# Graph attention on TensorE: the products behind V and the scores are cut anew, and two partial sums go through ScalarE and VectorE

## The edit

For a chunk of 128 input features, `left` multiplies `x_hi` by all four blocks of V (512 columns, high and low), and `x_lo` by blocks 0 to 2 (384 columns). `right` multiplies `x_lo` by block 3 and q (256 columns) and `x_hi` by the high and the low part of q (256 columns). There are two more pieces of sums: `x_lo` times block 3, and `x_hi` times the low part of q. ScalarE copies both to SBUF in one instruction (`copy_sums`); VectorE adds one to the scores before the mask and the other to block 3 of V (`add_v`) before V is split.

```diff
+        moving = sb("moving", [P, 2, CH, 12, P], F32R)
+        moving_hi, moving_lo = moving[:, 0, :, :, :], moving[:, 1, :, :, :]
...
+        side = sb("side", [P, 2, 2, P], F32)
+        alpha = side[:, :, 1, :]
...
-        V0, S0 = P, P + D
+        V0, W0, S0 = 0, D, D + P
...
             def left(E):
...
-                    for data, mov in ((x_hi, moving_hi), (x_hi, moving_lo), (x_lo, moving_hi)):
-                        mm = nc.tensor.matmul(vs_psum[:, E % 2, V0:V0 + LEFT], data[:, slot, i, E % PACK, :],
-                                              mov[:, i, 0:3, :], start=(n == 0), stop=(n == 3 * CH - 1))
+                    for data, mov, blocks in ((x_hi, moving_hi, CH), (x_hi, moving_lo, CH), (x_lo, moving_hi, CH - 1)):
+                        mm = nc.tensor.matmul(vs_psum[:, E % 2, V0:V0 + blocks * P], data[:, slot, i, E % PACK, :],
+                                              mov[:, i, 0:blocks, :], start=(n == 0), stop=(n == 3 * CH - 1),
+                                              skip_group_check=True)
...
             def right(E):
...
-                    for data, mov in ((x_hi, moving_hi), (x_hi, moving_lo), (x_lo, moving_hi)):
-                        mm = nc.tensor.matmul(vs_psum[:, E % 2, V0 + LEFT:S0 + P], data[:, slot, i, E % PACK, :],
-                                              mov[:, i, 3:q + 1:q - 3, :], start=(n == 0), stop=(n == 3 * CH - 1))
-                        n += 1
+                    nc.tensor.matmul(vs_psum[:, E % 2, W0:W0 + 2 * P], x_lo[:, slot, i, E % PACK, :],
+                                     moving_hi[:, i, 3:q + 1:q - 3, :], start=(n == 0), stop=(n == CH - 1),
+                                     skip_group_check=True)
+                    mm = nc.tensor.matmul(vs_psum[:, E % 2, S0:S0 + 2 * P], x_hi[:, slot, i, E % PACK, :],
+                                          moving[:, 0:2, i, q, :], start=False, stop=(n == CH - 1),
+                                          skip_group_check=True)
+                    n += 1
...
             # ScalarE
+            def copy_sums(E):
+                act.wait_ge(right_summed, E + 1)
+                sums = vs_psum[:, E % 2, W0:W0 + 3 * P].rearrange("p (k n) -> p k n", n=P)
+                nc.scalar.activation(side[:, E % 2, :, :], sums[:, 0:3:2, :], ACT.Copy).then_inc(sums_copied, 1)
             def split_v(E):
-                act.wait_ge(left_summed, E + 1)
-                act.wait_ge(right_summed, E + 1)
-                act.wait_ge(alpha_done, E + 1)
+                act.wait_ge(v_added, E + 1)
...
+                copy_sums(here[0])
                 split_v(here[0])
                 exponentials(here[0])
                 split_probs(here[0])
                 for e, E in enumerate(here[1:], 1):
+                    copy_sums(E)
                     if e >= 4:
                         normalise(here[e - 4])
                     exponentials(E)
...
             # VectorE
             def mask_scores(E):
...
-                dve.wait_ge(right_summed, E + 1)
+                dve.wait_ge(sums_copied, E + 1)
+                nc.vector.tensor_tensor(vs_psum[:, E % 2, S0:S0 + P], vs_psum[:, E % 2, S0:S0 + P], alpha[:, E % 2, :],
+                                        ALU.add).then_inc(scores_added, 1)
+                dve.wait_ge(scores_added, E + 1)
                 nc.vector.scalar_tensor_tensor(alpha[:, E % 2, :], vs_psum[:, E % 2, S0:S0 + P], 0.0,
...
+            def add_v(E):
+                dve.wait_ge(left_summed, E + 1)
+                last = vs_psum[:, E % 2, V0 + D - P:V0 + D]
+                nc.vector.tensor_tensor(last, last, side[:, E % 2, 0, :], ALU.add).then_inc(v_added, 1)
...
                 mask_scores(here[0])
+                add_v(here[0])
                 find_max(here[0])
                 split_v(here[0])
...
                 mask_scores(here[1])
                 find_max(here[1])
                 split_probs(here[0])
...
                 for e, E in enumerate(here[2:], 2):
...
                     split_probs(E)
+                    add_v(E)
                     mean_variance(here[e - 2])
                     split_v(E)
```

More of the change, by code:

```diff
@@ L90, in graph_attention_layernorm @@
         s_lo = sb("s_lo", [P, 4, 2, 2 * P], F32R)
-        moving_hi = sb("moving_hi", [P, CH, 12, P], F32R)
-        moving_lo = sb("moving_lo", [P, CH, 12, P], F32R)
+        moving = sb("moving", [P, 2, CH, 12, P], F32R)
+        moving_hi, moving_lo = moving[:, 0, :, :, :], moving[:, 1, :, :, :]
         x_hi = sb("x_hi", [P, 3, CH, PACK, P], F32R)
@@ L107, in graph_attention_layernorm @@
         v_lo = sb("v_lo", [P, 2, D], F32R)
-        alpha = sb("alpha", [P, 2, P], F32)
+        side = sb("side", [P, 2, 2, P], F32)
+        alpha = side[:, :, 1, :]
         probs_hi = sb("probs_hi", [P, 2, P], F32R)
@@ L193, in graph_attention_layernorm @@
         v_lo_done = sem("v_lo_done")
+        sums_copied = sem("sums_copied")
+        scores_added = sem("scores_added")
+        v_added = sem("v_added")
         alpha_done = sem("alpha_done")
@@ L970, in _ @@
                 split_probs(here[1])
+                add_v(here[1])
                 split_v(here[1])
@@ L1002, in _ @@
             statistics(tail[2])
+            add_v(tail[3])
             split_v(tail[3])
```

## What the kernel has to compute

```python
output = x @ weight
alpha  = (x @ wq) @ (x @ wk).T
alpha  = maximum(alpha, 0) * (adj != 0)
alpha  = softmax(alpha, axis=1)
y      = layernorm(x + alpha @ output)
```

## Baseline

| | before |
|---|---|
| time, median of 3 | 877.16 us (876.15 to 877.74) |
| profiled execution, its own time | 876.3 us |
| its span | 874.2 us |
| TensorE busy | 863.0 us (99%), 4,900 matmuls |
| VectorE busy | 607.1 us (69%) |
| ScalarE busy | 496.2 us (57%) |
| GpSimd busy | 649.2 us (74%) |
| share of TensorE in the chain that ended last | 93% |
| granted clock of TensorE, as a share of full speed | 0.997 |
| ScalarE, PSUM to SBUF, 128 x 256 float32 (L544) | 372 ns each |
| ScalarE, PSUM to SBUF, 128 x 512 float32 (L544) | 588 ns each |

### One profiled run, no edit

One profiled execution on the slowest core, in us unless ns is written; L12 is line 12 of the kernel. 1 busy time (PEld: TensorE's weight loads), 2 busy tenths in 40 slices (PEclk: granted clock), 3 DMA queues, 4 the chain that ended last, 5 costly groups with the idle time before them and its releaser, 6 DMA issues.

```text
span 874.2 us, 13887 instructions
## 1 busy us (share of the span) xinstructions
PE 863.0 (99%) x4900; PEld 786.8 (90%) x4900; DVE 607.1 (69%) x1591; ACT 496.2 (57%) x947; POOL 649.2 (74%) x480
## 2 busy tenths in 40 slices
PE   9999999999999999999999999999999999999996
PEld 6978999898998989989898998989989899998996
DVE  5866767767676776767668576776767667677676
ACT  5744655647465564655646465564655546566453
POOL 4979787788778787787878778787787887867531
PEclk9999999999999999999999999999999999999998
DMA  8241624426253361624426253361524516344141
GB/s 323 69 151 49 211 94 125 150 82 208 73 169 97 109 205 49 198 78 130 173 72 213 79 157 109 104 210 49 184 82 127 186 60 197 106 132 133 42 140 49
DMA packets 46869, 113.10 MB, mean 129 GB/s; under 512 B 5200, under 2 KB 5200, under 8 KB 42576
## 3 DMA queue, kind: packets, MB, share of 16 engines
q1 hardware_dynamic: 46800, 112.22, 39.5%
HBM read 78.64 MB, written 33.55 MB: 128 GB/s over the span
## 4 chain that ended last, share of the span: by engine, by line
PE 93%; POOL 5%; DMA 1%; ACT 1%; DVE 1%; issue 0%; POOLq 0%; SPq 0%
PE vs_psum L451 29%; PE vs_psum L467 20%; PE vs_psum L442 18%; PE q_psum L442 14%; PE out_psum L484 3%; PE out_psum L479 3%; PE out_psum L487 3%; POOL t_sum L693 1%; POOL t_lo L698 1%; POOL moving_lo L704 1%; POOL s_lo L709 1%; DMA xT_raw<-xT 1%; POOL x_lo L667 1%; PE q_psum L364 0%; PE out_psum L364 0%; PE out_psum L482 0%
## 5 line engine op out<-in xcount | busy, mean ns | idle before, releaser
L667 POOL TENSOR_TENSOR x_lo<-xT_raw,x_hi 128x1024 fp32r<-128x1024 f32 x61 | 145.8, 2401 | 83.0 <-ACT x_hi L528 62.2
L572 ACT ACTIVATE x_rows<-x_rows,shift,rstd 128x512 f32<-128x512 f32 x127 | 103.7, 817 | 129.2 <-DVE shift L886 129.2
L698 POOL TENSOR_TENSOR t_lo<-t_sum,t_hi 128x1024 fp32r<-128x1024 f32 x62 | 148.6, 2408 | 37.5 <-ACT t_hi L536 37.5
L451 PE MATMUL vs_psum<-moving_hi,x_hi 128*128 128x384 f32 x512 | 171.7, 335 | 0.0
L451 PE MATMUL vs_psum<-moving_lo,x_hi 128*128 128x384 f32 x512 | 171.5, 335 | 0.0
L451 PE MATMUL vs_psum<-moving_hi,x_lo 128*128 128x384 f32 x512 | 171.4, 335 | 0.0
L704 POOL TENSOR_TENSOR moving_lo<-tmp,moving_hi 128x512 fp32r<-128x512 f32 (+1 forms) x96 | 119.4, 1264 | 38.5 <-ACT moving_hi L549 38.5
L467 PE MATMUL vs_psum<-moving_hi,x_hi 128*128 128x256 f32 x512 | 143.8, 281 | 1.7 <-POOL moving_lo L704 1.7
L467 PE MATMUL vs_psum<-moving_hi,x_lo 128*128 128x256 f32 x512 | 144.4, 282 | 0.0
L467 PE MATMUL vs_psum<-moving_lo,x_hi 128*128 128x256 f32 x512 | 144.3, 282 | 0.0
L549 ACT ACTIVATE moving_hi<-tmp 128x512 fp32r<-128x512 f32 (+1 forms) x128 | 77.5, 609 | 73.1 <-DVE tmp L794 72.7
(11 more groups left out here) (120 smaller groups left out, 1988.2 us busy)
## 6 DMA issues: line engine op xcount, KB each, us to landing
xT_raw<-xT SPq DMA_DIRECT2D x32, 1024.0 KB, 5.3
x_rows<-rows SPq DMA_DIRECT2D x128, 256.0 KB, 3.7
y_rows<-x_rows SPq DMA_DIRECT2D x128, 256.0 KB, 2.9
adj<-adjT SPq DMA_DIRECT2D x32, 256.0 KB, 4.3
wqk_raw<-wqkT SPq DMA_DIRECT2D x4, 512.0 KB, 5.2
w_raw<-w SPq DMA_DIRECT2D x1, 1024.0 KB, 12.1
```

What stands on the lines that cost most here:

```text
L451: mm = nc.tensor.matmul(vs_psum[:, E % 2, V0:V0 + LEFT], data[:, slot, i, E % PACK, :], mov[:, i, 0:3, :], start=(n == 0), stop=(n == 3 * ...
L572: nc.scalar.activation(x_rows[:, E % RING, :], x_rows[:, E % RING, :], ACT.Identity, bias=shift[:, c:c + 1], scale=rstd[:, c:c + 1]).then_ ...
L667: nc.gpsimd.tensor_tensor(x_lo[:, g % 3, 2 * part:2 * part + 2, :, :], xT_raw[:, 2 * part:2 * part + 2, :, :], f32(x_hi[:, g % 3, 2 * part ...
L698: nc.gpsimd.tensor_tensor(t_part(t_lo, u, g, 2 * part), t_sum[:, 2 * part:2 * part + 2, :, :], f32(t_part(t_hi, u, g, 2 * part)), ALU.subt ...
```

## Expected

The prediction took TensorE to bound the kernel before the change; 877.2 less 4.6 for issues, plus stalls of 35 and 11, gave 918 us. It put the likeliest time at 909 us, range 884 to 926.

## Timing with the edit

New time over old: 1.0858, so slower.

| | before | after |
|---|---|---|
| time, median (6 runs each, measured together) | 877.14 us (876.15 to 878.02) | 952.15 us (950.35 to 952.55) |
| ratio, 95% interval | | 1.0858 (1.0847 to 1.0869) |
| span of the profiled execution | 874.2 us | 950.0 us |
| TensorE in the chain that ended last | 93% | 31% |
| VectorE, ScalarE in that chain | 1%, 1% | 32%, 27% |

A forecast was written before the change was run, and what follows sets the result against it.

The forecast's parts named there:

- a round of about 5.1 us: ScalarE in elements 4 to 7 of a unit: from about 3.6 to about 5.1 us, against TensorE's 4.17 us.
- the lag: ScalarE falls behind 0.95 us an element, 2.9 us at element 7; the last low part of t comes 4.4 us later.
- the first element's stall: TensorE waits for low probabilities at a unit's first element: 0.7 us in 16 units, 11 us.
- The slack: Low part of t was 1.4 us ahead of the fourth product; stall 2.5 us in 14 full units, 35 us.
- The saved issue: TensorE, one matmul less a chunk: 875 ns becomes 866 ns, about 4.6 us back over 512 chunks.
- Shading it down: Whole kernel: likeliest time 909 us instead of the summed 918 us, as idle time may absorb some lag.
- The rival: ScalarE's lag fits the slack at both places, only saved issues count: 872.5 us; chance of over 0.2% faster 0.11.

## Afterwards

### Why the prediction was wrong

**The direction and the mechanism held.** The forecast was that ScalarE, not TensorE, would set the pace of elements 4 to 7 of a unit with a round of about 5.1 us against 4.17 us, and that the low part of t, which GpSimd makes from ScalarE's split and the products of the next unit read, would be late. The trace has a round of 5.12 us, over ScalarE and VectorE together, and waits on that part in each of 14 units. The time, 952.15 us, is outside the range of 884 to 926.

**The main cause.** ScalarE and VectorE work on an element in turns, each down its own list in order, and the change put the addition to V behind the low probabilities, so that V's high part, the split of x or t and the next element's copy all stand behind it. The ring is 5.12 us, TensorE needs an element every 4.2 us, and a unit of 52.7 us became one of 57.3 us. It is mostly the waiting, not the work: with the addition to V issued before the statistics, nothing left out, the kernel took 896.9 us, 55 us less; with the copy of the unit's second element also ahead of the first's high probabilities, 882.6 us. The new matmuls alone, without the copies and additions, took 876.8 us.

**The step that failed: what the lag starts from.** The forecast let the lag start from nothing at element 4 (2.9 us at element 7, 4.4 us for the last low part of t), had no term for elements 1 to 3, and booked 0.7 us at the first element as a separate stall. But the first element's delay is the start of the same lag. The second element's scores were masked 2.97 us after the first's, because ScalarE copied their sums behind the first's high probabilities; before it was 1.72 us. Elements 1 to 3 gave none of it back: from first mask to fifth it was 15.3 us after, 14.1 us before. So 1.3 us were there already, and 2.8 us came on top up to the eighth. Counted from the unit's first `left`, the last low part of t came 5.6 us later, where 4.4 was forecast.

With only that copy moved ahead of the first's high probabilities, the kernel took 939.7 us, 12.4 less. The time from first mask to fifth fell by 0.8 us, and so did the distance from unit to unit: the early lag does reach the unit's end. The size of the first element's stall (11 us) was about right in itself.

**The slack.** Before, the last low part of t was ready 1.4 us ahead of its product. 4.4 less 1.4 is 3.0 us, but 2.5 was put down, with no reason given; that is 7 us in 14 units. The loss is 4.6 us in a full unit, where 2.5 + 0.7 less 0.3 for the saved issues, 2.9 us, were forecast. Of the 4.6, 5.6 less 1.4 is 4.2 us, and the first element's 0.7 us is inside it, not on top; the other 0.4 us was not followed up.

**The saved issue gave nothing.** The forecast took 4.6 us for one matmul less a chunk, with 228 ns for one of 512 columns. That was read in the products; in `left` a pair of them takes 0.47 us, about 233 ns each. So it was in `attend` before the change, three matmuls in 0.70 us. An element takes 4.2 us as before, and the kernel with the new matmuls alone had a ratio of 0.9999 (0.999 to 1.0008).

The section "Wait — 56ns, not 53.3ns?" of the Trainium skill's page "TensorE: Matmul & The Clock Gate" gives columns over 2.4 GHz and about 2.5 ns for each matmul, 215.7 ns at 512 columns. By that page 512 matmuls less are an estimate of 1.3 us, and not even that was seen, as the interval of the ratio ends at 0.9 us less. The trace's 228 and 233 ns are above the page's figure, and the measurement decides.

**Shading it down.** The terms came to 918 us, and 909 was given because some of the lag might be absorbed. No row showed that. Against 952 us, 918 lacked the 4.6 us of the issues, the lag carried from the first elements, the 7 us of the slack, and the ends of the kernel: 4.4 us were lost up to the first full unit and 7 us in the last two units, which had no term beyond a stall of 0.7 us. The 0.7 us booked separately in each full unit goes the other way, 10 us in 14 units.

**The rival** that the lag stays within the slack and only the saved issues count (872.5 us) would have needed both delays to be smaller, and there was no saving. Without the addition to V the kernel took 888.3 us and no wait on t's low part was left, so the lag of copy and addition to the scores does fit in the slack, but with the addition to V behind the low probabilities it doesn't.

### What to carry to other kernels

When two engines hand an element back and forth, follow the ring once round and compare it with the bounding engine's round; what counts is how much longer it is, times the elements until something resets it, plus the lag with which it enters, less the slack. Put a new instruction as early in an engine's list as its data allow: here the position of one was worth 55 us. But look at what it then holds back: with the splits of x and t moved ahead of V's, only 31 us came back, as V's high part was late instead. Read a matmul's cost from rows of the same pattern, not from another stage.

### What the runs showed of the hardware

A 512-column matmul of this type is not one price. After the change, TensorE's timeline (start, length; the first line has two matmuls):

```profile
477.85 0.63 PE L459 MATMUL vs_psum<-moving,x_hi 128*128 128x512 f32 x2
478.32 0.33 PE L459 MATMUL vs_psum<-moving,x_lo 128*128 128x384 f32 x1
478.49 0.63 PE L459 MATMUL vs_psum<-moving,x_hi 128*128 128x512 f32 x2
```

The pair takes 0.47 us from start to start, about 233 ns each. Twelve matmuls of the products, also of 512 columns, take 2.72 to 2.74 us, 227 to 228 ns each. Why they differ wasn't tried.

An engine's list holds back what is ready. The last matmul of `right` of a unit's second element ended at 478.01 us, and ScalarE's copy of its sums began at 480.14 us, behind the high probabilities of the first, which themselves waited for VectorE:

```profile
477.73 0.28 PE L479 MATMUL vs_psum<-moving,x_hi 128*128 128x256 f32 x1
```

The Trainium skill's page "PSUM — Partial Sum Buffer", section "Engine vs sequencer instructions", says that the queues of ScalarE and VectorE are strictly first in, first out. The trace agrees, with 2.1 us between ready and started.
